# Masking the score blocks of linear attention: a ScalarE copy and a GpSimd select in place of a VectorE multiply

### What does this kernel compute?

```python
def _feature_map(t, K):
    f = jnp.einsum('hdf,bhld->bhlf', K, t)
    feats = jnp.concatenate([softmax(f, axis=-1), softmax(-f, axis=-1)], axis=-1)
    return jnp.maximum(feats, EPS)
q, k, v = _heads(x @ Wq), _heads(x @ Wk), _heads(x @ Wv)
qf, kf = _feature_map(q, Kq), _feature_map(k, Kk)
kv = jnp.cumsum(kf[:, :, :, None, :] * v[..., None], axis=2)
o = jnp.einsum('bhlf,bhldf->bhld', qf, kv)
z = jnp.einsum('bhlf,bhlf->bhl', qf, jnp.cumsum(kf, axis=2)) + EPS
o = o / z[..., None]
y = o.transpose(0, 2, 1, 3).reshape(x.shape[0], x.shape[1], H * HD)
return y @ Wo
```

### Which lines change?

ScalarE copies the four score blocks from PSUM bank 2 to SBUF (`AM`) and signals `ar_ready`; GpSimd runs `affine_select` over them in place, which writes 0 where the query's index is below the key's, and signals `am_ready`. The next step's `scores` waits for the copy, `attend` for the select. VectorE's multiply and the triangle `causal` that it read are gone. In the order of work `mask` keeps its place on each engine.

```diff
@@ -455,9 +455,6 @@
 
                 step(nc.gpsimd.memset(rawK[0:D1].rearrange("p s j f -> p (s j) f")[:, :, D1:P], 0.0))
                 step(nc.gpsimd.memset(rawK[D1:P].rearrange("p s j f -> p (s j) f")[:, :, 0:D1], 0.0))
-                step(nc.gpsimd.memset(causal[:, :], 1.0))
-                step(nc.gpsimd.affine_select(out=causal[:, :], in_=causal[:, :], compare_op=ALU.is_ge, fill=0.0,
-                                             base=0, pattern=[[1, P]], channel_multiplier=-1))
                 step(nc.gpsimd.iota(topi[:, 0, :], [[1, E1]], base=0, channel_multiplier=0))
                 nc.gpsimd.tensor_copy(iota8[:, :], topi[:, 0, :]).then_inc(S["consts"], 1)
                 pool.wait_ge(S["consts"], 1)
...
@@ -508,8 +505,14 @@
                 F = feature_rows(u).rearrange("p h f -> p (h f)")
                 nc.gpsimd.tensor_scalar(F, F, 3.0e38, EPS_F, ALU.min, ALU.max).then_inc(S["feat_ready"], 1)
 
+            def mask(k):
+
+                pool.wait_ge(S["ar_ready"], k + 1)
+                nc.gpsimd.affine_select(out=AM[:, k % 2], in_=AM[:, k % 2], compare_op=ALU.is_ge, fill=0.0,
+                                        base=0, pattern=[[0, 4], [1, P]], channel_multiplier=-1).then_inc(S["am_ready"], 1)
+
             own = dict(consts=consts, consts2=consts2, gate0=gate0, norm_q=power("q"), norm_f=power("f", 2), norm_a=power("a", NT), norm_m=power("m", 2),
-                       gate_wo1=gate_wo1, f_shift=f_shift, f_sum=f_sum)
+                       gate_wo1=gate_wo1, f_shift=f_shift, f_sum=f_sum, mask=mask)
             program(lambda name, k: own[name](k) if name in own else None)
 
         @block.scalar
...
@@ -642,6 +645,12 @@
                 act.wait_ge(S["tk_ps"], k + 1)
                 nc.scalar.copy(TK[:, k % 2], bank[6][:, :].rearrange("p (h t) -> p h t", h=4)).then_inc(S["tk_ready"], 1)
 
+            def mask(k):
+                if k >= 2:
+                    act.wait_ge(S["o_ps"], k - 1)
+                act.wait_ge(S["a_ps"], k + 1)
+                nc.scalar.copy(AM[:, k % 2], bank[2][:, :].rearrange("p (h t) -> p h t", h=4)).then_inc(S["ar_ready"], 1)
+
             def y_turned(i, r):
                 act.wait_ge(S["wt_ps"], 2 * i + r + 1)
                 nc.scalar.copy(YLT[:, 4 * r:4 * r + 4, :], bank[7][:, :].rearrange("p (k t) -> p k t", k=4)).then_inc(S["wt_ready"], 1)
...
@@ -921,13 +930,6 @@
                     dve.wait_ge(S["n_ready"], u - 1)
                 step(nc.vector.tensor_reduce(fsum[:, u % 2, :], feature_rows(u).rearrange("p h (s f) -> p (h s) f", s=2), AX.X, ALU.add))
                 nc.vector.reciprocal(frec[:, u % 2, :], fsum[:, u % 2, :]).then_inc(S["r_ready"], 1)
-
-            def mask(k):
-                if k == 0:
-                    dve.wait_ge(S["consts"], 1)
-                dve.wait_ge(S["a_ps"], k + 1)
-                nc.vector.tensor_tensor(AM[:, k % 2], bank[2][:, :].rearrange("p (h t) -> p h t", h=4),
-                                        causal[:, :].unsqueeze(1).broadcast_to([P, 4, P]), ALU.mult).then_inc(S["am_ready"], 1)
 
             def sum_kv(k):
                 i, g = k // 4, k % 4
...
@@ -1306,7 +1308,7 @@
                 pe.wait_ge(S["tq_ready"], k + 1)
                 pe.wait_ge(S["tk_ready"], k + 1)
                 if k >= 1:
-                    pe.wait_ge(S["am_ready"], k)
+                    pe.wait_ge(S["ar_ready"], k)
                 for j in range(4):
                     ins = mm(bank[2][:, j * P:(j + 1) * P], TK[:, k % 2, j, :], TQ[:, k % 2, j, :])
                 ins.then_inc(S["a_ps"], 1)
...
```

More of the change, by code:

```diff
@@ L258 @@
     var_a rstd_a xn_a hT_ps_a hT_a f_ps raw_ready min_ready max_ready m_ready e_ready r_ready n_ready feat_ready v_ready
-    tq_ps tq_ready tk_ps tk_ready a_ps am_ready o_ps kv_ps yl_ready kvs_ready wt_ps wt_ready wo_ps wo_added
+    tq_ps tq_ready tk_ps tk_ready a_ps ar_ready am_ready o_ps kv_ps yl_ready kvs_ready wt_ps wt_ready wo_ps wo_added
     var_m rstd_m xn_m hT_ps_m hT_m lg_ps lm_ready le_ready gv_ps sm_ready fu_ready ex_ps ex_read
@@ L278, in build @@
         ones_rows = sb("ones_rows", [P, 1])
-        causal, expo, iota8 = sb("causal", [P, P]), sb("expo", [P, NT]), sb("iota8", [P, E1])
+        expo, iota8 = sb("expo", [P, NT]), sb("iota8", [P, E1])
         xin, xb0, xb1 = sb("xin", [P, NT, C]), sb("xb0", [P, NT, C]), sb("xb1", [P, NT, C])
@@ L675, in _ @@
                 maxima_turn=maxima_turn, warm_exp=warm_exp, s2=s2, pv_out=pv_out, out0_turn=out0_turn, turn_x=turn_x, gate_up=gate_up, turn_h=turn_h,
-                turn_a=turn_a, f_raw=f_raw, f_exp=f_exp, value=value, turn_q=turn_q, turn_k=turn_k, project_turn=project_turn,
+                turn_a=turn_a, f_raw=f_raw, f_exp=f_exp, value=value, turn_q=turn_q, turn_k=turn_k, mask=mask, project_turn=project_turn,
                 project_turn2=project_turn2, turn_m=turn_m, router=router, gate_value=gate_value)
@@ L1041, in _ @@
                 quant_x=quant_x, hidden=hidden, quant_h=quant_h, down_add=down_add, norm_a=norm_a, scale_a=scale_a, f_shift=f_shift, f_sum=f_sum,
-                mask=mask, sum_kv=sum_kv, divide=divide, divided=divided, project_add=project_add, norm_m=norm_m, scale_m=scale_m,
+                sum_kv=sum_kv, divide=divide, divided=divided, project_add=project_add, norm_m=norm_m, scale_m=scale_m,
                 router=router, fuse=fuse, gather=gather, finish=finish)
```

### What did one profiled run look like?

How to read it: one execution, slowest core, us unless ns; L and a number is a source line. 1 busy time by engine, 2 the same in 40 slices (tenths; PEclk the granted TensorE clock), 3 DMA queues, 4 the chain that set the end, 5 groups by cost and what they waited for, 6 DMA issues and landing times.

```text
span 294.1 us, 4546 instructions; the slowest of 8 cores (290.9 to 294.1 us)
## 1 busy us (share of the span) xinstructions
PE 249.9 (85%) x1616; PEld 175.8 (60%) x1623; DVE 218.5 (74%) x522; ACT 146.1 (50%) x266; POOL 105.3 (36%) x95
## 2 busy tenths in 40 slices
PE   0477989999999859717788999999989999999993
PEld 0233432333343556305467888988988988888993
DVE  7586899999838797899999883877592364548553
ACT  1525988787767631723465455456222243262220
POOL 4970000000002210367998997688581000000000
PEclk9999999999999995985999999999996899999999
DMA  4999600000000000000000000000000000000000
GB/s 109 224 202 290 193 1 2 3 1 3 1 1 3 0 2 0 1 0 1 0 0 3 0 2 0 2 0 2 0 0 2 0 3 1 2 0 0 18 3 18
DMA packets 9702, 8.04 MB, mean 27 GB/s; under 512 B 3472, under 2 KB 8528, under 8 KB 9680
## 3 DMA queue, kind: packets, MB, share of 16 engines
q1 hardware_dynamic: 9680, 7.76, 10.3%
HBM read 7.46 MB, written 0.26 MB: 26 GB/s over the span
## 4 chain that ended last, share of the span: by engine, by line
PE 61%; DVE 23%; POOL 6%; ACT 4%; issue 3%; DMA 1%; SPq 1%; DVEq 0%; POOLq 0%; ACTq 0%
PE bank L1049 53%; DVE xn L754 4%; PE bank L1288 3%; POOL left L505 3%; DVE fsum L922 2%; DVE NM L811 2%; PE bank L1341 1%; POOL left L509 1%; DVE right L721 1%; DVE fmin L915 1%; DMA left<-in_L_attn_W_qkv_v 1%; DVE fmax L916 1%; POOL left L496 1%; PE bank L1212 1%; POOL left L498 1%
## 5 line engine op out<-in xcount | busy, mean ns | idle before, releaser
L1049 PE MATMUL bank<-right 128*32 128x256 f32 (+1 forms) x425 | 62.7, 387 | 3.6 <-DVE NM L811 1.1
L811 DVE TENSOR_REDUCE NM<-bank 128x1 f32<-128x512 f32 x64 | 40.5, 682 | 4.7 <-PE bank L1049 3.7
L1049 PEld LDWEIGHTS bank<-right 128*32 128x32 f32 (+1 forms) x432 | 20.2, 104 | 39.0 <-issue 15.2
L582 ACT ACTIVATE right<-bank 128x512 f32<-128x512 f32 x64 | 37.2, 596 | 11.5 <-PE bank L1049 9.8
L1049 PEld LDWEIGHTS bank<-right,left 128*128 128x128 f32 x320 | 38.6, 197 | 6.0 <-DVE left L929 3.6
L1049 PE MATMUL bank<-right,left 128*128 128x65 f32 x320 | 39.4, 280 | 1.9 <-DVE left L929 1.9
L505 POOL TENSOR_TENSOR left<-left,frec 128x1024 f32<-128x1024 f32 x16 | 30.5, 1908 | 4.4 <-DVE frec L923 4.3
L1049 PE MATMUL bank<-right,w 128*128 128x256 f32 x128 | 30.6, 382 | 0.3 <-DVE right L1016 0.3
L626 ACT ACTIVATE left<-left 128x1024 f32<-128x1024 f32 x16 | 16.9, 1058 | 24.0 <-POOL left L498 24.0
L470 POOL TENSOR_TENSOR rstd_f<-var_f,expo 128x2 f32<-128x2 f32 x2 | 1.4, 710 | 75.3 <-DVE var_f L749 75.3
L1016 DVE TENSOR_TENSOR right<-right,bank 128x256 f32<-128x256 f32 x32 | 13.3, 421 | 18.0 <-ACT right L671 17.9
(11 more groups left out here) (213 smaller groups left out, 428.0 us busy)
## 6 DMA issues: line engine op xcount, KB each, us to landing
w<-in_L_ffn_W SPq DMA_DIRECT2D x2, 1024.0 KB, 13.4
left<-in_L_wmod SPq DMA_DIRECT2D x2, 384.0 KB, 6.5
left<-in_L_attn_Wq SPq DMA_DIRECT2D x1, 512.0 KB, 6.1
left<-in_L_attn_Wk SPq DMA_DIRECT2D x1, 512.0 KB, 7.0
wv<-in_L_attn_Wv SPq DMA_DIRECT2D x1, 512.0 KB, 6.6
wo<-in_L_attn_Wo SPq DMA_DIRECT2D x1, 512.0 KB, 9.3
xin<-in_L_attn_x SPq DMA_DIRECT2D x1, 256.0 KB, 3.1
left<-in_L_attn_Kq SPq DMA_DIRECT2D x2, 128.0 KB, 7.4
```

What stands on the lines that cost most here:

```text
L582: nc.scalar.activation(PT[:, m % 4, 2 * (p % 2):2 * (p % 2) + 2, :].rearrange("p j t -> p (j t)"), bank[3 + p % 3][:, :], ACT.Exp, scale=f ...
L811: nc.vector.tensor_reduce(NM[:, i, h:h + 1], bank[u % 3][:, :], AX.X, ALU.max, negate=True).then_inc(S["s1_red"], 1)
L1049: return nc.tensor.matmul(o, l, r, start=start, stop=stop)
```

### What were the times without the change?

| what | value |
|---|---|
| time, median of 3 runs | 295.56 us (295.47 to 295.80) |
| the profiled execution: its time, its span | 295.79 us, 294.1 us (core 6, the slowest) |
| busy share of the span: TensorE, VectorE, ScalarE, GpSimd | 85%, 74%, 50%, 36% |
| the mask multiply (L929), 16 times, first and last start | 0.69 us each, at 146.2 and 239.0 us |
| two of its starts in a row, in mid stretch | 189.93 and 196.10 us, 6.17 us apart |
| the 128x512 copy of `turn_q` out of PSUM on ScalarE (L639) | 0.58 us |
| turning one step's queries and keys (L1288), in the chain | 0.87 us |
| ScalarE busy from 160 to 220 us | 29.1 of 60 us |
| granted TensorE clock from 220 to 230 us | 0.66 (1.00 in the other stretches of 10 us from 150 us on) |

### What happened to the run time?

New time over old: 1.0081, so slower.

The kernel after the change took 298.05 us (median; 297.09 to 298.42) where the kernel before took 295.66 us (295.47 to 295.80). The ratio is 1.0081, with a 95% interval of 1.0066 to 1.0096: slower by 2.4 us, under half of the 5.6 us that were forecast, and inside the forecast range. The ratios leave out executions in a slower state of the chip, in which all cores of a die show a lower clock; the medians of the times hold them.

What follows compares the result with a forecast made beforehand. The prediction took GpSimd to bound the first half of linear attention's stretch and TensorE to be bound later. Its terms, 4.4 - 1.2 + 1.5 + 2 - 1 = +5.7 us, gave 301.2 us, range 296.8 to 306.0 us.

Steps and rivals of the forecast that it cites:

- GpSimd bounds the stretch, and its step grows.: First half of linear attention's stretch, 158 to 174 us: GpSimd bounds; a 1.1 us select grows its step from 5.0 to 6.2.
- Four steps at +1.1 us, less 1.2 us of relief of VectorE: +3.2 us.: GpSimd-bound stretch: four selects add 4.4 us, less about 1.2 for two multiplies VectorE loses around 146 and 153 us.
- Longer short steps from 176 to 220 us: +1.5 us.: From 176 to 220 us GpSimd's 6.2 us equals TensorE's 6.17 us step, so only shorter steps stretch: +1.5 us.
- The longer way from scores to attend, two stalls of 1 us, less 1 us for the multiply at 219 us.: Scores to attend takes 1.9 us, not 0.7: last steps stall, +2 us; removing the multiply at 219.45 us returns about 1.
- Stalls of TensorE may also lower its granted clock ... that widens the upper side.: TensorE stalls may lower its granted clock, 0.66 from 220 to 230 us; no size given, only a wider upper range.
- the clock's 0.66: TensorE's granted clock from 220 to 230 us in the kernel before, as the prediction cited it.
- Its way to a faster kernel: VectorE sets early steps, GpSimd's idle time absorbs selects, TensorE passes the 220 us halt: about 293.5 us; chance faster 0.09.
- the first term: GpSimd-bound stretch: four steps at +1.1 us less 1.2 us of VectorE relief, +3.2 us.
- the second: Shorter steps from 176 to 220 us stretch to GpSimd's 6.2 us: +1.5 us.

### Why the prediction had the direction right and the size wrong

**Main cause of the outcome.** ("Clamp" is GpSimd's last operation on each of the 16 feature units, "block" one of the 16 score blocks, counted from 0; times are of typical cores, spans 292.9 us before and 294.6 after.) GpSimd bounds the kernel where the features are built, and the change gives it a select of 0.636 us in each step there. Its step went from 5.1 to 5.7 us, and its tenth clamp came 4.2 us later (184.38 against 180.20 us). GpSimd had no room there before (core 6; window, its length, PE, PEld, DVE, ACT, POOL, clock; PE is busy all the time as well, so it takes the runs to tell which of the two sets the pace):

```profile
...
160.00:170.00 10.00, 10.00 (x78) 8.76 (x77) 8.91 (x22) 5.69 (x11) 9.66 (x10) 1.00 0.00 1
...
```

Two runs show it. With selects of the same size added to the kernel before, on a tile that nobody reads or waits for, the tenth clamp came 3.5 us later and the kernel took 299.59 us against 295.98. With the select alone left out of the change, GpSimd's step was 5.1 us again, the tenth clamp at 179.58 us, and the kernel took 294.70 us against 295.75.

The last run also splits the outcome in two. On its core 0 the last block came at 233.33 us; the change as it is had it at 239.48 and the kernel before at 237.79. So on these cores the select costs 6.2 us, and a ScalarE copy in place of VectorE's multiply gives back 4.5 us, 3.1 of them from block 12 to block 13, where a stretch of half clock on TensorE near 220 us was gone. All 8 cores of the profiled execution before had that stretch; with the change two had it, and shorter. That is why 1.7 us was left at the end on the cores compared. (Core 0 is typical of the kernel without the select, whose median span was 288.6 us over 7 executions; four of 8 cores of the profiled execution had a half-clock stretch from 160 to 167 us, ended 3.4 to 4.5 us later than it, and the slowest core makes the time.) The slowest core, which the metric takes, lost 2.4 us (in the profiled execution it was one with two further half-clock stretches, from 144 and from 223 us, mean clock 0.952 against 0.962, and a span of 296.6 us). Half clock there costs the kernel before 3.1 us: with TensorE's idle time ahead of it filled by matmuls that nobody reads, it took 292.68 us against 295.75.

Step by step:

- **GpSimd bounds the stretch, and its step grows.** Right. The size of a step was off: the select was put at 1.1 us by scaling the 128x128 one by four (0.292 us times four is 1.17), and takes 0.636; the step grew to 5.7 us, not 6.2.
- **Four steps at +1.1 us, less 1.2 us of relief of VectorE: +3.2 us.** Measured +4.2 us, by another division. The relief was small: with the select left out the sixth clamp came 0.6 us earlier than before. With the select, the kernel was already 1.8 us later by then: the multiply of block 0 at 145.0 us had become a select at 148.9 us, behind GpSimd's normalization and clamp, and TensorE halted for 4.3 us and then ran at half clock. From the sixth to the tenth clamp four steps brought 0.6 us each, 2.4 in all. How much of the 1.8 us is the work and how much the places in the queues is settled only in part: with the selects that nobody waits for, 0.6 us of it was there. The half clock as such is hardly in it: with the select left out one core ran at half clock from 146 to 153 us and still had its sixth clamp at 157.70 us.
- **Longer short steps from 176 to 220 us: +1.5 us.** Missed, with the select's size. From the tenth clamp to block 10 the kernel lost nothing (4.2 us, then 4.1). GpSimd's step of 5.7 us fits into TensorE's four steps there, which took 6.4 us on average (5.3, 6.2, 5.7 and 8.4); the chain of waits now runs through GpSimd, but at the same pace.
- **The longer way from scores to attend, two stalls of 1 us, less 1 us for the multiply at 219 us.** About right: from block 10 to block 12 the kernel lost 1.7 us, with TensorE waiting 0.57 and 0.99 us for the select. Behind that, at the router's tokens, it waited 1.3 us less than before (0.46 us against 1.13 and 0.63).
- **"Stalls of TensorE may also lower its granted clock ... that widens the upper side."** This is the step that failed. The clock did fall in a new place, near 150 us, where TensorE's rate mattered little on the cores compared. Near 220 us, where TensorE sets the pace, the low clock went away on six of 8 cores. Blocks 12 and 13 came 4.0 us closer together, and 2.7 of that are left for the clock when the 1.3 us of waiting is taken off; in the kernel before, filling the idle time shortened the same step by 2.5 us. The prediction had the clock's 0.66 in its table and took it as fixed, or as something that could only get worse. Its way to a faster kernel named this gain and tied it to VectorE's shorter queue. The runs bear that out in part. With the multiply gone and no select in its place TensorE's halts shrank to 0.46 and 0.73 us and no core had the low clock. But the shorter queue is neither enough nor needed: with the last five blocks alone moved off VectorE the kernel took 296.63 us against 295.98, because on six cores the low clock only came 4 us earlier, and it was missing on six of 8 cores with the first eleven blocks alone moved, and on five of 8 with the selects that nobody waits for, though VectorE multiplied all the late blocks in both. What decides stays open: the clock held after one halt (1.7 us at 223 us, with the early blocks moved) and fell after a shorter one (1.1 and 0.6 us at 219 us, before), and after the same halt (1.13 and 0.68 us) it fell on three cores and held on five. So how much of the clock comes back is not something that this record lets one forecast.

Without the clock the sum was off by about 1 us: +4.2, 0, +1.7 and -1.3 make 4.6 us on the cores compared, against the forecast 5.7. That it was no further off is in part luck, as the first term was 1.0 us too small and the second 1.5 us too large. Another comparison gives 5.0 us: the median span was 294.7 us over 5 executions after the change, and 289.7 us over 4 executions of the kernel before with its idle time filled, whose profiled execution had no low clock near 220 us. Over 28 executions of the kernel before as it is, a core's span lay between 288.6 and 295.9 us, with a median of 292.8.

After the result one theory was that the places in the queues made the loss. They make little of it where they are, as 3.5 of the 4.2 us up to the tenth clamp were there with selects that nobody waits for, and places further ahead are worse: with copy and select placed ahead of the exponential and the division, block 0's select came 3.5 us sooner and the kernel took 305.11 us, 7 us more than with the change as it is. GpSimd waited 9.1 us for scores up to its tenth clamp, with a division behind that it could have done, in place of 0.7 us.

### What carries over to other kernels?

Before work is moved to an engine with a low average load (36% here), look at its load in the stage where the work lands: GpSimd was at 9.7 of 10 us there, and the 0.6 us more in each of its steps were 0.6 us more in the kernel's until TensorE became the bound. An operation that waits for the end of a chain is better placed behind the work that can go on without it, even if its own consumer waits a little: the other order cost 7 us here. And a stretch of half clock in the bounding stage is worth as much as a term of the sum: here ten matmuls that nobody reads, put where TensorE sat idle for 1.1 us, saved 3.1 us, and a change that only shifts the gap can win or lose as much. Look at all cores before one is called typical: in four of the kernels measured here, the changed one among them, some cores had the stretch near 220 us and others did not.

### What did the runs show of the hardware?

- A select on GpSimd costs 0.292 us for 128x128 and 0.636 us for 128x512 fp32: scaling the small one by size overstates the large one by 84%. The clamp of 128x1024, with one input too, took 1.04 us, and the shifts of 128x512, with two inputs, 1.04 us as well.
- In the kernel before TensorE's granted clock went to half (1.2 GHz) after idle times of 1.1 and 0.6 us that followed a stretch of dense work, and stayed there for 3.4 to 6.8 us though TensorE was busy again (3.78 of 4 us, then 4.00 of 4). The same idle times do not always do it: with the selects that nobody waits for they were 1.13 and 0.68 us on all 8 cores, and the clock fell on three.
- Half clock costs by where it falls: from 160 to 167 us it put the tenth clamp 2.6 us back on a core of the kernel without the select, and from 146 to 153 us on another nothing was seen by the sixth clamp.
- Spans of cores with the same program differ, in the kernel before by up to 7 us (288.6 to 295.9). The mean clock goes with it (0.973 at 288.6 us, 0.959 at 293.8), though not up to the longest (0.960 at 295.5). A time that is the slowest of 8 cores hides what the median core shows: without the select the kernel took 294.70 us against 295.75, and the median span was 288.6 us against 292.8.
